# Layer norm rows on three engines, and a new order of loads ahead of a selective scan

## The edit

Rows of layer norm: of the eight tiles of a round, VectorE computes 0 and 1, ScalarE 2 to 5 (as scale * x + shift, with the new `shift` = -mean * rstd from VectorE), GpSimd 6 and 7. Loads: the w3 of expert 0 is loaded with the w1 of all experts, in a place of its own; its w2 follows at the end of the preparation; the other seven experts are loaded together at unit 2. Of chunk 0 the B rows are loaded at chunk 2 of the preparation and the C rows at chunk 6, each with a semaphore count of its own. The delta rows of units 3, 4 and 5 are issued from ScalarE's queue. Tiles 2 and 3 of the experts are gathered into another buffer, earlier. In unit 0 the product of expert tile 0 stands between the halves of the unit, and ScalarE evaluates gates 0 and 1 in one go.

```diff
-EARLY = 2
+BY_ACT = (3, 4, 5)
+LN_SPLIT = dict(rows_v=(0, 2), rows_a=(2, 6), rows_p=(6, 8))
+EARLY = 1
...
+        def rows_ready(eng, tiles):
+            i, local = divmod(tiles - 1, 2 * TPC)
+            for name, (a, b) in LN_SPLIT.items():
+                count = (b - a) * i + min(max(local + 1 - a, 0), b - a)
+                if count:
+                    eng.wait_ge(S[name], count)
+        def rows_at(j):
+            return ya[0][:, j - 2, :] if j in (2, 3) else xr[j % XR]
...            # SyncE
             for e in range(E):
                 load_up(e, w1, w1_in)
+            load_up(0, w3, w3_in)
...
             for c in range(NCH):
                 if c == 1:
                     sp.wait_ge(S["inv_step"], NGRP)
-                    load_up(0, w3, w3_in)
...
-                    load_down(0)
-                if c == 3:
-                    sp.wait_ge(S["tab_ready"], 1)
-                    count_landed(0)
-                    load_up(1, w3, w3_in)
-                    load_down(1)
-                if c + 1 < NCH:
-                    store_bc(c + 1)
-                if c == 0:
+                if c == 2:
                     sp.wait_ge(S["bc_put0"], 32)
                     sp.wait_ge(S["etab_ready"], 1)
                     for q in range(P // DG):
-                        load_bc(0, q)
+                        load_rows_of(0, 0, q)
+                if c == 3:
+                    sp.wait_ge(S["tab_ready"], 1)
+                if c + 1 < NCH:
+                    store_bc(c + 1)
                 if c == NCH - 2:
...
                     load_dd(0)
+                    for q in range(P // DG):
+                        load_rows_of(0, 1, q)
                 store_dd(c)
                 if c == NCH - 2:
                     load_dd(1)
-                    count_landed(1)
+                    load_down(0)
+            count_landed(0)
             for u in range(UNITS):
                 c, g = u // G, u % G
-                if u >= 2:
+                if u >= 2 and u not in BY_ACT:
                     load_dd(u)
-                for e in {2: range(EARLY, 5), 3: range(5, E)}.get(u, ()):
-                    load_up(e, w3, w3_in)
-                    load_down(e)
-                if u == 3:
+                if u == 2:
+                    for e in range(EARLY, E):
+                        load_up(e, w3, w3_in)
+                        load_down(e)
                     for e in range(EARLY, E):
                         count_landed(e)
...            # GpSimd
-                for t in range(2 * TPC * i + TPC, 2 * TPC * (i + 1)):
+                for t in range(2 * TPC * i + LN_SPLIT["rows_p"][0], 2 * TPC * (i + 1)):
...
-            gather(0)
-            gather(1)
+            for j in range(4):
+                gather(j)
             for h in range(KC):
                 po.wait_ge(S[f"dd_put0{h}"], 16 * NCH // 2)
-            for j in range(2, XR):
+            for j in range(4, XR):
                 gather(j)
...            # ScalarE
+            def normalize(i):
+                ac.wait_ge(S["ln_stats"], i + 1)
+                for t in range(2 * TPC * i + LN_SPLIT["rows_a"][0], 2 * TPC * i + LN_SPLIT["rows_a"][1]):
+                    ac.activation(row[:, t, 0:D], xin[:, t, :], ACT.Identity, bias=shift[:, t:t + 1],
+                                  scale=rstd[:, t:t + 1]).then_inc(S["rows_a"], 1)
             deviation(0)
+            normalize(0)
...
-                if q % 2 == 0 and q + 2 < NCH:
-                    deviation(q // 2 + 1)
+                if q + 2 < NCH:
+                    if q % 2 == 0:
+                        deviation(q // 2 + 1)
+                    else:
+                        normalize(q // 2 + 1)
...
+            def load_rows(u):
+                ac.wait_ge(S["exp_done"], u - 1)
+                ac.wait_ge(S["du_put"], u - 1)
+                for q in range(P // DG):
+                    ac.dma_start(dd[DG * q:DG * q + DG, u % 2, :, :].rearrange("p k c -> p (k c)"),
+                                 dd_d[u * DG:u * DG + DG, :]).then_inc(dd_in[u % 2], 16)
...
             put_du(0)
             exps(0)
+            evac_xt(1)
             ac.preload_act_table_set("silu_and_others")
             gate(0)
-            evac_xt(1)
+            gate(1)
             ac.preload_act_table_set("exp_and_others")
+            put_du(1)
             exps(1)
+            load_rows(3)
             for j in range(1, FT):
                 u = j
-                first = j < SINGLE or j % 2
+                first = 1 < j < SINGLE or j > 1 and j % 2
                 if first:
                     ac.preload_act_table_set("silu_and_others")
-                    if j > 1:
-                        gate(j)
-                if u < UNITS:
+                    gate(j)
+                if 1 < u < UNITS:
                     put_du(u)
-                if j == 1:
-                    gate(j)
+                if u + 2 in BY_ACT and u > 1:
+                    load_rows(u + 2)
                 evac_ht(j - 1)
...            # VectorE
+                ve.scalar_tensor_tensor(shift[:, bass.ds(q8, 2 * TPC)], mv[:, :, 0], -1.0, rs, ALU.mult, ALU.mult)
                 ve.tensor_copy(rstd[:, bass.ds(q8, 2 * TPC)], rs).then_inc(S["ln_stats"], 1)
-                for t in range(TPC):
+                for t in range(*LN_SPLIT["rows_v"]):
...
                 half_unit(u, 0)
+                if u == 0:
+                    silu(u)
                 half_unit(u, 1)
                 keep_states(u)
-                if u == 0:
-                    silu(u)
```

More of the change, by code:

```diff
@@ L75, in program @@
         w3 = sb("w3", [P, E * KC * H])
-        oh_b = [w3[:, h * GRP * 2 * FTP:(h + 1) * GRP * 2 * FTP].rearrange("p (t a j) -> p t a j", t=GRP, a=2)
+        hot = w3[:, KC * H:]
+        oh_b = [hot[:, h * GRP * 2 * FTP:(h + 1) * GRP * 2 * FTP].rearrange("p (t a j) -> p t a j", t=GRP, a=2)
                 for h in range(HOT)]
-        oh_a = [w3[:, 3456 + h * GRP * P:3456 + (h + 1) * GRP * P].rearrange("p (t j) -> p t j", t=GRP) for h in range(HOT)]
-        spare = w3[:, 6528:7040]
-        backwards = w3[:, 7040:7040 + FTP]
+        oh_a = [hot[:, 3456 + h * GRP * P:3456 + (h + 1) * GRP * P].rearrange("p (t j) -> p t j", t=GRP) for h in range(HOT)]
+        spare = hot[:, 6528:7040]
+        backwards = hot[:, 7040:7040 + FTP]
         iota128 = spare[:, 0:P]
@@ L168, in program @@
         rstd = cut(NT)
+        shift = cut(NT)
         rn = cut(NT)
@@ L226, in program @@
         delta_ps = [fb[1], pt]
-        names = """passed x_in0 x_in1 const_in const2_in pad_ready xn_put w1_in w_in0 w_in1 w_in2 w_in3 w_in4 w_in5 w_in6 w_in7 w_landed ln_stats ln_var ln_sd ln_rows0 ln_rows1
+        names = """passed x_in0 x_in1 const_in const2_in pad_ready xn_put w1_in w_in0 w_in1 w_in2 w_in3 w_in4 w_in5 w_in6 w_in7 w_landed ln_stats ln_var ln_sd rows_v rows_a rows_p
         ln_tr ln_ev ln_mm ln_lgt ln_back skip_ready acc_put pool_const dve_const small_tr small_cp cp_ready norm_sq
@@ L232, in program @@
         pr_xd pr_dp0 pr_dp1 pr_dh0 pr_dh1 pr_ab pr_ex pr_ln pr_de pr_du bc_put0 bc_put1 dd_put00 dd_put01 dd_put10
-        dd_put11 pr_ids pr_re bc_in dd_in0 dd_in1 exp_done du_put dbu_done scan_done low_kept h_ready hd_done hc_done sum_done state_cleared y1_done
+        dd_put11 pr_ids pr_re b_in bc_in dd_in0 dd_in1 exp_done du_put dbu_done scan_done low_kept h_ready hd_done hc_done sum_done state_cleared y1_done
         ytr_done ya_done hc_last xr_in0 xr_in1 xr_in2 xr_in3 xr_in4 xr_in5 xtr_done xt_done a_done b_done gate_done silu_done
@@ L316, in _ @@
             for q in range(NCH):
-                sp.wait_ge(S[f"ln_rows{q % 2}"], TPC * (q // 2 + 1))
+                rows_ready(sp, TPC * (q + 1))
                 sp.dma_start(xn_v[q], row[:, TPC * q:TPC * q + TPC, 0:D]).then_inc(S["xn_put"], 16)
@@ L351, in load_dd, with load_rows_of @@
                                  dd_d[u * DG:u * DG + DG, :]).then_inc(dd_in[u % 2], 16)
+            def load_rows_of(c, r, q):
+                n = r * NS + NH * q
+                src = bc_d[c:c + 1, n:n + NH, :].rearrange("o n c -> o (n c)").to_broadcast([DG, NH * CH])
+                sp.dma_start(bc[DG * q:DG * q + DG, c % 2, r, :, :], src).then_inc(S["b_in" if c == r == 0 else "bc_in"], 16)
             def load_bc(c, q):
                 for r in range(2):
-                    n = r * NS + NH * q
-                    src = bc_d[c:c + 1, n:n + NH, :].rearrange("o n c -> o (n c)").to_broadcast([DG, NH * CH])
-                    sp.dma_start(bc[DG * q:DG * q + DG, c % 2, r, :, :], src).then_inc(S["bc_in"], 16)
+                    load_rows_of(c, r, q)
             def load_down(e):
@@ L370, in _ @@
             sp.wait_ge(S["acc_put"], 16 * NCH)
-            sp.wait_ge(S["ln_rows0"], NT // 2)
-            sp.wait_ge(S["ln_rows1"], NT // 2)
+            rows_ready(sp, NT)
             load_sorted(1)
@@ L427, in _ @@
                         sp.wait_ge(S["hd_done"], len(SHARED) * c)
```

(36 more changed lines are left out.)

## What the kernel has to compute

```python
xn = layernorm(x)                                   # x: (2, 2048, 256), float32
# branch 1: tokens sorted by nearest of 8 means, selective scan over the sorted sequence
buckets = argmax(l2norm(xn) @ l2norm(means).T);  sort_idx = argsort(buckets, stable)
u = xn[sort_idx].T
x_dbl = x_proj @ u                                  # 32 rows dts, 16 rows B, 16 rows C
C = C + (means @ prompt.T)[sorted buckets].T
delta = softplus(dtw @ dts + dtb)
h_t = exp(delta_t * A) * h_(t-1) + (delta_t * u_t) * B_t     # 256 channels x 16 states
y_t = sum_n(h_t * C_t) + Ds * u_t;  unsorted again
# branch 2: 8 experts, the best 2 of each token
h = silu(xn @ w1[e]) * (xn @ w3[e]);  ffn = sum of p_e * (h @ w2[e])
out = x + y + ffn
```

## Where the time went without the edit

| | before |
|---|---|
| median of 3 runs | 763.33 us (759.96 to 765.33) |
| profiled execution, its own time | 760.63 us |
| span of the trace | 758.9 us |
| VectorE (DVE) busy | 654.1 us (86%) |
| TensorE (PE) busy | 641.0 us (84%) |
| GpSimd (POOL) busy | 564.8 us (74%) |
| ScalarE (ACT) busy | 508.0 us (67%) |
| DVE's share of the chain that ended last | 66% |

### Profiler output for the unedited kernel

The page is one execution under the profiler, slowest core; times in us unless marked ns, Lnnn a source line. Parts: engine busy times, 40 slices in busy tenths (PEclk is TensorE's granted clock), DMA queues, the critical chain, the costliest instruction groups (busy, mean ns, idle before and its releaser), DMA issues.

```text
span 758.9 us, 14159 instructions
## 1 busy us (share of the span) xinstructions
PE 641.0 (84%) x4602; PEld 414.8 (55%) x4602; DVE 654.1 (86%) x879; ACT 508.0 (67%) x979; POOL 564.8 (74%) x372
## 2 busy tenths in 40 slices
PE   2741996878999998999999989999999989999993
PEld 1431964445565555655655556566555555556562
DVE  4858976979999999999999999999999999999110
ACT  1321674977777777777877777777777777775431
POOL 3637840147788888988887899889889988989753
PEclk9965897879999999999999999999999999999998
DMA  7992499899944755574565468457645755452333
GB/s 204 361 344 83 137 246 387 295 315 259 200 98 111 155 132 118 140 153 104 126 161 115 97 149 172 94 105 174 154 95 119 168 132 101 88 99 43 51 37 42
DMA packets 66277, 116.99 MB, mean 154 GB/s; under 512 B 12104, under 2 KB 46496, under 8 KB 64160
## 3 DMA queue, kind: packets, MB, share of 16 engines
q1 hardware_dynamic: 44048, 88.78, 40.6%
q0 software_dynamic: 19824, 27.16, 21.1%
q10 hardware_dynamic: 2336, 0.15, 0.2%
HBM read 80.78 MB, written 35.27 MB: 153 GB/s over the span
## 4 chain that ended last, share of the span: by engine, by line
DVE 66%; PE 11%; issue 9%; POOL 7%; DMA 3%; ACT 2%; DVEq 1%; ACTq 0%; SPq 0%; POOLq 0%
DVE ring L1039 35%; DVE pb L1030 20%; POOL xs_d L460 5%; DVE pb L1039 5%; PE py L1311 3%; DVE ring L1052 3%; PE fb L1287 3%; PE fa L1287 2%; POOL w2x L467 1%; DMA xs_d<-w2x,pos_a 1%; PE py L1307 1%; DMA pool<-xs_d 1%; DMA ring<-xs_d 1%; DMA bc<-in_L_ffn_w_gate_dram 1%; PE pt L1282 1%
## 5 line engine op out<-in xcount | busy, mean ns | idle before, releaser
L508 POOL TENSOR_TENSOR ring<-ring,bc 128x1024 f32<-128x1024 f32 (+1 forms) x127 | 272.5, 2165 | 21.5 <-DVE state L1047 16.1
L1039 DVE TENSOR_TENSOR_SCAN ring<-ring,state,pb 128x512 f32<-128x512 f32 x225 | 277.4, 1269 | 4.6
L658 ACT ACTIVATE ring<-late,aneg 128x512 f32<-128x512 f32 x256 | 164.6, 728 | 1.9 <-DMA late<-dd_d 1.9
L1030 DVE TENSOR_TENSOR pb<-fb,bc 128x1024 f32<-128x1024 f32 x128 | 157.2, 1228 | 2.2
L1287 PE MATMUL fb<-w,pool 128*128 x284 | 135.3, 599 | 3.3 <-DVE pool L1085 3.3
L1287 PE MATMUL fa<-w,pool 128*128 x284 | 135.5, 600 | 2.5 <-ACT pool L692 2.5
L1311 PE MATMUL py<-w2x,pool 128*128 x568 | 135.8, 382 | 0.0
L495 POOL DMA_INDIRECT out_dram<-pool,tab x65 | 103.4, 1591 | 34.0 <-DMA out_dram<-late,ids 14.2
L484 POOL DMA_INDIRECT pool<-xn_d,tab x71 | 72.0, 1015 | 63.3 <-DVE ids L991 31.2
L1311 PEld LDWEIGHTS py<-w2x,pool 128*128 128x128 f32 x568 | 103.6, 192 | 11.4
L1287 PEld LDWEIGHTS fb<-w,pool 128*128 128x128 f32 x284 | 54.3, 192 | 57.1 <-issue 55.4
(11 more groups left out here) (228 smaller groups left out, 841.5 us busy)
## 6 DMA issues: line engine op xcount, KB each, us to landing
late<-dd_d SPq DMA_DIRECT2D x256, 128.0 KB
bc<-bc_d SPq DMA_DIRECT2D x64, 256.0 KB, 4.9
w<-in_L_ffn_w_dram SPq DMA_DIRECT2D x16, 512.0 KB, 9.1
ring<-in_L_attn_x_dram SPq DMA_DIRECT2D x8, 512.0 KB, 4.6
out_dram<-ring SPq DMA_DIRECT2D x8, 512.0 KB, 7.6
xn_d<-w2x SPq DMA_DIRECT2D x8, 512.0 KB, 8.4
dd_d<-pool SPq DMA_DIRECT2D x8, 512.0 KB, 5.6
w2x<-in_L_ffn_w_dram SPq DMA_DIRECT2D x8, 512.0 KB, 10.7
```

The costliest lines, as they stand in the source:

```text
L508: return po.tensor_tensor(r, r, bc[:, u // G % 2, 1, states, :].rearrange("p n c -> p (n c)"), ALU.mult)
L658: ins = ac.activation(ring[:, u % RING, n, :], dd[:, u % 2, 0, :], ACT.Exp, scale=aneg[:, NH * g + n:NH * g + n + 1])
L1030: ve.tensor_tensor(pb[:, :].rearrange("p (n c) -> p n c", n=2), pd[:, :].rearrange("p (o c) -> p o c", o=1).to_broadcast([P, 2, CH]), bc[: ...
L1039: ve.tensor_tensor_scan(b if n == NH - 1 and shared(u) else r, r, b, state[:, NH * g + n:NH * g + n + 1], ALU.mult, ALU.add).then_inc(S["s ...
```

## On the chip

Change in run time: +0.67%.

| | before | after |
|---|---|---|
| median, 16 runs each | 764.18 us | 768.92 us |
| profiled execution, its own time | 760.63 us | 768.98 us |
| span of the trace | 758.9 us | 767.3 us |
| ratio after / before | | 1.0067, 95% interval 1.0045 to 1.0090 |

The kernel became slower by 0.7%, about 5 us, where 8.5 us of gain were forecast. The traced execution of before took 760.63 us, 3.6 us under its median, and that of after is at its own median, so the spans differ by 8.4 us where the medians differ by 4.7.

What follows compares the result with a forecast made beforehand. VectorE was taken to bound the kernel until its last tenth, so only an earlier start of the scan units counts: layer norm 3 + preparation 1 + first units 4.5 = 8.5 us, 763.3 to about 755 us, between 749 and 761.

Steps and rivals of the forecast that it cites:

- Less data loaded in the preparation: Preparation of the chunks: less data loaded while the sorted rows come in, estimated 1 us gain, B rows now ahead of other transfers.
- The strongest way to a slower kernel: Seven experts' weights start together at unit 2, rows of units 3 to 5 land 4 us late each, VectorE stalls thrice: 767 us.
- Layer norm, 3 us: Ahead of the scan units: VectorE sheds two rows a round, 2.5 less 1 us; GpSimd's last round, 1.5 us; sum 3 us.
- Layer norm and preparation together, 4 us up to unit 0: Ahead of the scan units: layer norm's 3 us and the chunk preparation's 1 us, both counted as an earlier start.
- silu(0) between the halves of unit 0, with gates 0 and 1 together and the gather earlier, 4.5 us: First units: the accumulator is freed 3.8 us earlier; 4.5 of VectorE's 5.3 us of waiting for TensorE counted as gain.
- From unit 1 on nothing changes, the end moves along: From unit 1 on: order of the scan units unchanged, the end behind them moves along with their start.

## Review

### Why the prediction was wrong

The main cause: the change asks for the w2 weights of expert 0 at the end of SyncE's queue. They are issued at 151.85 us and land at 159.03 us, where before they were issued at 115.24 us. TensorE's first value product (xn @ w3 of expert tile 0) waits for them until 159.33 us (151.73 before), since one count stands for the w3 and w2 of an expert, and VectorE, which needs that product for silu(0), stood still for 8.88 us in the middle of scan unit 0. (silu(k) is VectorE's product silu(gate) * value of expert tile k, and h is what it gives.) With this load and its count alone put back early the changed kernel took 757.49 us instead of 768.92, ratio to before 0.9883 (0.9846 to 0.9919) instead of 1.0067.

One trace of each kernel, in us; from silu(8) on all take the same time to 0.3 us:

| kernel | median | unit 0 starts | from there to silu(2) | to silu(8) |
|---|---|---|---|---|
| before | 764.18 | 150.87 | 21.80 | 73.54 |
| before, this w2 late | 768.85 | 150.71 | 22.17 | 77.60 |
| the change | 768.92 | 150.34 | 29.88 | 82.40 |
| the change, w2 early | 757.49 | 147.13 | 21.11 | 74.29 |
| the same, silu(0) behind unit 0 | 756.00 | 146.96 | 19.82 | 74.58 |
| w2 early, ScalarE's order of before | 758.07 | 144.40 | 22.15 | 76.59 |
| w2 late, ScalarE's order of before | 765.12 | 146.03 | 25.96 | 82.33 |
| w2 late, B and C rows together | 767.47 | 146.90 | 28.79 | 82.91 |

The late load costs 82.40 - 74.29 = 8.1 us behind the start of unit 0. The start itself lies anywhere from 144.40 to 150.34 us in the six changed kernels, with no order by this load, so the 11.4 us between the medians needn't all be the load's. Made late alone in the kernel before, this load costs time there too (768.85 us, ratio 1.0065, 1.0030 to 1.0100), but mostly by another road: the product began at 156.20 us and cost 0.4 us up to silu(2), and the rows of later units, whose loads wait in SyncE's order until all weights have landed, held up ScalarE's exponentials by up to 4.72 us and cost the other 3.7.

Point by point:

- **Less data loaded in the preparation, counted as 1 us of gain.** This is the step that failed. It counted the loads that leave the preparation (weights of expert 1, B and C rows) and put the move of the w2 of expert 0 to the end at nothing, without asking when it is first needed. It cost 8.1 us behind the start of unit 0, and up to 11 by the medians.
- **The strongest way to a slower kernel** was sought at units 3 to 5, with the rows of these units late behind seven experts' weights. ScalarE spent no time waiting for rows in the change (0.0 us, below). The late transfer was that of expert 0, and it acted at unit 0; that 767 us lie near the 768.92 measured is luck. Before, with these loads in SyncE's order, ScalarE's exponentials had 1.9 us of such waiting. In the change with the w2 early they waited again, 1.96 us for the rows of unit 6, the first that SyncE loads behind the weights, and VectorE lost 0.6 us there. The two pages' lines, after and before:

```profile
L686 ACT ACTIVATE ring<-late,aneg 128x512 f32<-128x512 f32 x256 | 164.6, 728 | 0.0
```

```profile
L658 ACT ACTIVATE ring<-late,aneg 128x512 f32<-128x512 f32 x256 | 164.6, 728 | 1.9 <-DMA late<-dd_d 1.9
```

- **Layer norm, 3 us.** The right way, and near in size: 2.3 us on average, 1.3 in the change's own trace. VectorE read the logits at 47.63 us before and at 46.29 us after; in five further kernels with the new rows at 44.08 to 45.67 us, and at 46.94 us in one more with the old rows. On average that is 45.0 against 47.3 us. VectorE reached its wait for them some 1.3 us earlier, and the wait shortened from 7.6 to 6.7 us on average; each of the two had been put at 1.5 us. ScalarE's rows cost 0.59 us each (0.52 us of busy time), GpSimd's 1.27 us. No table load stood among them (the next came at 45.82 us); the Trainium skill, "ScalarE: Activation LUTs", section "Table sets: the hidden batching unit", says that cheap functions such as identity are in every set, and the trace agrees.
- **Layer norm and preparation together, 4 us up to unit 0.** The traced run of the change shows 0.5 us (150.34 against 150.87 us), but the five further kernels with this preparation, up to small edits of its loads, began unit 0 at 144.40 to 147.13 us, against 150.71 us in the other kernel with the old one. 4 us was a fair size; one trace would have misled here. Why the traced run of the change starts unit 0 so late stays open.
- **silu(0) between the halves of unit 0, with gates 0 and 1 together and the gather earlier, 4.5 us.** Wrong even without the late w2. From the start of unit 0 to silu(2) it was 21.80 us before, 29.88 us after, and 21.11 us in the change with the w2 early: 0.7 us of gain, not 4.5, and up to silu(8) even that is gone (73.54 and 74.29 us). silu(1) did come 8 us earlier (155.16 us), 3.7 of them from the earlier start, but silu(2) then waited 4.22 us, since in front of ScalarE's copy of h stand the exponentials of unit 1 (2.56 us) and the four row loads of unit 3 (1.76 us). With the w2 early and silu(0) put back behind the unit the kernel took 756.00 us (ratio 0.9860), no worse. With the w2 early and ScalarE's order of before instead it took 758.07 us (0.9913): the exponentials then waited 4.00 us for the last store of deltas and gate 1 behind them. The stall moves from one tile to the next.
- **ScalarE's new order as a second cost** is not shown. Gate 1 stands behind the late product, and ScalarE waited 10.69 us for it with the exponentials and the copy of h behind. With ScalarE's order of before and the w2 late the kernel took 765.12 us (ratio 1.0019, 0.9991 to 1.0048), 3.8 us less than the change. But the wait before silu(0) stayed at 9.03 us, the one of 4.16 us before silu(2) only moved to silu(3) (4.54 us), and from the start of unit 0 to silu(8) it took as long (82.33 and 82.40 us). Its trace is shorter because unit 0 began 4.3 us earlier, ahead of the first instruction in which the two kernels differ.
- **From unit 1 on nothing changes, the end moves along.** This held from unit 8: the time from silu(8) to silu(70) is the same before and after to 0.02 us. The stalls lay ahead of it.

Without the late load the gain is 764.6 - 757.5 = 7.1 us by the medians (8.9 by the ratio), near the 8.5 forecast, but that is luck: in the traces, layer norm and preparation give 3.7 us, and the first units, put at 4.5, lose 0.75. What stays open: the trace of before is of an execution near the fast end of its runs (760.63 us), and its span differs from that of the changed kernel with the w2 early by 3.0 us where the medians differ by 7.1. Where a usual run of before spends the other 4 us isn't in a trace; the rows of the early units behind the weights, with 1.9 us of waiting even in that fast execution, are a candidate that wasn't tried. Nor is it settled what the 3.8 us between the medians with the two orders of ScalarE (w2 late) are, nor whether the split of the B and C rows costs anything: with both put back to chunk 0, and the w2 late, the kernel took 767.47 us, ratio 1.0034 (0.9998 to 1.0070).

### What to carry to other kernels

When a diff reorders one in-order queue of loads, list for each transfer that moved back the first instruction that waits for it, and compare its new landing time with that instruction's start in the trace; what leaves the queue early is the smaller half of the question. Here the consumer did not even read the late matrix: one count stood for two, and so the first product of w3 waited for w2. Shortening the work ahead of one wait is worth only the distance to the next engine's wait: with the w2 early, VectorE's 3.99 us before silu(1) turned into 4.22 us before silu(2). And traces of two kernels are compared over stretches, from one event to the next: two of them differed by 4.2 us of span, all of it ahead of the first edited instruction.

### What the runs showed of the hardware

- A switch of ScalarE's table cost 1.28 us and nothing more: the load began 0.02 us after the instruction in front, and the gate behind it started 0.01 us after its end.

```profile
151.61 0.37 ACT L730 COPY pool<-pt 128x256 f32<-128x256 f32 x1 [0.32 <-PE pt L1309]
152.00 1.28 ACT L789 ACT_TABLE_LOAD   x1
153.29 0.60 ACT L766 ACTIVATE pool<-fa 128x512 f32<-128x512 f32 x1
```

- Four row loads issued by ScalarE held up its next copy by 1.96 us; so moving loads to another queue isn't free for the engine that issues them. The Trainium skill, "DMA: Bandwidth & Descriptors", section "Issuing engines are not separate DMA queues", says that starting DMAs from several engines saves only the time to initiate them; the trace shows that time, 1.84 us for the four, now paid by ScalarE.
- The late product also ran slower, since TensorE's clock had fallen meanwhile: with TensorE idle, the granted clock was 1.00 from 153 to 155 us and 0.50 from 157 to 159 us. The stretches of after, then one of before: from:to, us, busy of PE, PEld, DVE, ACT, POOL (instructions), granted clock, DMA share, GB/s.

```profile
159.30:162.80 3.50, 3.47 (x5) 1.65 (x6) 0.00 (x0) 0.00 (x0) 0.00 (x0) 0.55 1.05 363
162.90:166.20 3.30, 3.30 (x9) 1.39 (x8) 3.23 (x4) 1.60 (x2) 0.00 (x0) 1.00 1.04 299
```

```profile
151.80:153.60 1.80, 1.80 (x5) 0.50 (x4) 1.76 (x3) 1.79 (x3) 1.38 (x2) 1.00 0.96 337
```

  Behind 7.8 us of idling the late product ran at a mean of 0.55 of 2.4 GHz, so nearly all at 1.2 GHz, and took 3.49 us; the next two products took 1.88 us each at 2.4 GHz. Before, the same product followed another without a gap, had a granted clock of 1.00 and took 1.88 us. So some 1.6 us of VectorE's 8.88 are the clock's.
